# Emitting attention scores two key chunks earlier, across query-block boundaries, in a pre-norm transformer layer on eight cores

## The chip, the cores and the metric

One Trainium2 chip, eight cores. Every core runs the same program on its own batch element, and nothing is exchanged between cores. The metric is the device time of one execution in microseconds, taken on the slowest core; lower is better.

## The reference, cut to what matters

```python
# x: (8, 2048, 1024) float32; 16 heads of 64
def attn(x):
    q, k, v = (einsum('bsd,hde->bhse', x, w) + b for each of q, k, v)
    scores = softmax(einsum('bhse,bhte->bhst', q, k) / 8, axis=-1)
    att = einsum('bhst,bhte->bhse', scores, v)
    return concat_heads(att) @ wo.T + bo
def ffn(x):                       # hidden width 4096, ternary weights
    h = silu(x @ w1.T * s1) * (x @ w2.T * s2)
    h = gelu(h @ h1.T * sh1)
    h = gelu(h @ h2.T * sh2)
    return h @ w3.T * s3
x = x + attn(layernorm(x))
x = x + ffn(layernorm(x))
```

## The kernel before

A core handles 2048 tokens. The stages come one after the other: the load and the first layer norm, the projections of head pair 0 and of all V, the attention, the output projection with the second layer norm's sums, and the feed-forward part, which streams its weights through three buffers and is made of matmuls on TensorE (PE) alone, back to back. The change touches only the order of PE's instructions in the attention.

**The attention's tiling.** Two heads (64 rows each) form a pair; there are `NPAIR` = 8 pairs `j`. The 2048 queries are cut into four blocks `qq` of `TQ` = 512. `ILIST` lists the 32 pairs (j, qq), and `I` is its index: I = 4j + qq. For each I a loop runs over `TC` = 16 chunks `c` of 128 keys. So 512 chunks are worked on in all, and each has three steps:

- the score step S_c, `emit_scores` (L424, matmuls at L435): two matmuls, one per head, each on 64 rows, into half `c % 2` of the PSUM tile `ps_sc`. Its wait on `s_exp` lets it go when the exponential of the chunk two earlier is done, which frees that half;
- the exponential on ScalarE (ACT), L836: one instruction per chunk, from `ps_sc` into slot `c % 4` of `pbuf`, with the pair's bias `cneg`. It waits for the chunk's scores (`s_scx`) and for `s_att` to reach the chunk's number less three: the value step of the chunk four earlier, which read the same `pbuf` slot, must be done;
- the value step A_c, `emit_att` (L442, matmuls at L456): two matmuls, `ps_aE` and `ps_aO`, that add the chunk's values (and, in a 65th row, the sum of the exponentials) over all 16 chunks of I.

**The boundary between two I.** Each head has only one accumulator. When A_15 of I is done, VectorE (DVE) copies both out (four instructions, L194 and L820), and A_0 of I + 1 waits for the last copy through `s_dcp`.

**The order on PE** is that of the code. Before, the loop over c emits S_c, then A_(c-2). At c = 0 and 1 the value steps are A_14 and A_15 of the I before. So the order around a boundary is S_0, A_14, S_1, A_15, S_2, A_0 (with the wait), S_3, A_1 and so on: three score steps of the new I stand ahead of the wait.

**Side work** sits between the chunks by the dictionary `side`: in the first block (qq = 0) of pairs 0 to 6 four projections of the next pair (`emit_proj`, L389 to L407, 16 matmuls each, at L399) behind c = 0, 4, 8 and 12; in qq = 1 and 2 two norm products each (L496) behind c = 1 and 3; in qq = 3 one small product (L516) behind c = 1. All use the one tile `ps_x`, which DVE empties (L473 for a projection).

ACT's program is one block for each pair, and each such block begins with a load of the activation table (the rows name it ACT_TABLE_LOAD at L836). Neither ACT's, DVE's nor SyncE's program is touched by the diff.

The wait by which the score step, and the one by which the exponential, is held:

```python
                wv_ = exp0 + I * TC + c - 1      # emit_scores
                if wv_ > 0:
                    t.wait_ge(s_exp, wv_)
...
                                wv_ = att0 + I * TC + c - 3      # exponentials, ScalarE
                                if wv_ > 0:
                                    sc.wait_ge(s_att, wv_)
```

Of the kernel before, what the change touches and what calls it, by code (L numbers as in the profile page):

```python
# [16 lines left out]
TC = S // 128  # L17
# [41 lines left out]
def build_nc():  # L59
# [96 lines left out]
    with es:  # L156
# [35 lines left out]
        def vop(v, meth, *a, **kw):  # L192
            v.wait_ge(s_v, n["v"])  # L193
            getattr(v, meth)(*a, **kw).then_inc(s_v, 1)  # L194
            n["v"] += 1
            return n["v"]
# [144 lines left out]
        NI = len(ILIST)  # L341
# [27 lines left out]
        with (  # L369
# [97 lines left out]
            with nc.Block() as blk:  # L467
# [270 lines left out]
                for j in range(NPAIR):  # L738
                    I0 = 4 * j
                    jn = j + 1  # L740
                    have_next = jn < NPAIR

                    if j == NPAIR - 1:
                        @blk.gpsimd
                        def _(g):
                            g.wait_ge(s_pe, proj_pe[(NPAIR - 1, "k", 1)])
                            g.dma_start(wo_sb, wo_d).then_inc(s_wqkv, 16)

                    for qq in range(4):
                        I = I0 + qq  # L750

                        @blk.tensor
                        def _(t, j=j, qq=qq, I=I, jn=jn, have_next=have_next):
                            side = {}
                            if qq == 0 and have_next:
                                for gi, (w, hh) in enumerate(
                                        (("q", 0), ("q", 1), ("k", 0), ("k", 1))):
                                    side.setdefault(gi * 4, []).append(
                                        ("proj", jn, w, hh))
                            elif qq == 1 and have_next:  # L760
                                side[1] = [("qn", jn, 0)]
                                side[3] = [("qn", jn, 1)]
                            elif qq == 2 and have_next:
                                side[1] = [("kn", jn, 0)]
                                side[3] = [("kn", jn, 1)]
                            elif qq == 3 and have_next:
                                side[1] = [("cr", jn)]
                            for c in range(TC):
                                emit_scores(t, I, c)
                                if c <= 1 and I >= 1:  # L770
                                    emit_att(t, I - 1, TC - 2 + c)
                                if c >= 2:
                                    emit_att(t, I, c - 2)
                                for item in side.get(c, ()):
                                    kind = item[0]
                                    if kind == "v":
                                        emit_vchunk(t, item[1])
                                    elif kind == "proj":
                                        emit_proj(t, item[1], item[2], item[3])
                                    elif kind == "qn":  # L780
                                        qn_pe[(item[1], item[2])] = emit_norm(
                                            t, item[1], item[2], s2q_val[item[1]])
                                    elif kind == "kn":
                                        kn_pe[(item[1], item[2])] = emit_norm(
                                            t, item[1], item[2], s2k_val[item[1]])
                                        if item[2] == 1:
                                            pe_knrm[item[1]] = n["pe"]
                                    else:
                                        emit_crep_T(t, item[1])
                            if I == NI - 1:  # L790
                                emit_att(t, I, TC - 2, exp_wait=True)
                                emit_att(t, I, TC - 1, exp_wait=True)

                        @blk.vector
                        def _(v, j=j, qq=qq, I=I, jn=jn, have_next=have_next):
                            if qq == 0 and have_next:
                                for w, hh in (("q", 0), ("q", 1),
                                              ("k", 0), ("k", 1)):
                                    emit_evac_one(v, jn, w, hh)
                                emit_qk_tail(v, jn)  # L800
                            elif qq == 1 and have_next:
                                c_qn_V(v, jn)
                            elif qq == 2 and have_next:
                                c_kn_V(v, jn)
                            elif qq == 3 and have_next:
                                emit_cneg_V(v, jn)
                            jj, qqq = ILIST[I]
                            v.wait_ge(s_att, att0 + (I + 1) * TC)
                            for kk, ps_a in ((2 * I, ps_aE), (2 * I + 1, ps_aO)):
                                if kk >= 2:  # L810
                                    v.wait_ge(sdd[kk % 2], 16 * (kk // 2))
                                dtmp_vals[kk] = vop(
                                    v, "tensor_copy",
                                    dtmp[64:65, (kk % 2) * 1024:(kk % 2) * 1024 + TQ],
                                    ps_a[64:65, :])
                            vop(v, "tensor_copy",
                                q_sb[0:64, jj * S + qqq * TQ: jj * S + (qqq + 1) * TQ],
                                ps_aE[0:64, :])
                            v.wait_ge(s_v, n["v"])
                            v.tensor_copy(  # L820
                                q_sb[64:128, jj * S + qqq * TQ: jj * S + (qqq + 1) * TQ],
                                ps_aO[0:64, :]).then_inc(s_dcp, 1)
                            n["dcp"] += 1

                    @blk.scalar
                    def _(sc, j=j, I0=I0):
                        for qq in range(4):
                            I = I0 + qq
                            for c in range(TC):
                                if qq == 0 and c == 0:  # L830
                                    sc.wait_ge(s_cg, j + 1)
                                sc.wait_ge(s_scx, scx0 + I * TC + c + 1)
                                wv_ = att0 + I * TC + c - 3
                                if wv_ > 0:
                                    sc.wait_ge(s_att, wv_)
                                sc.activation(  # L836
                                    pbuf[:, (c % 4) * 1024:(c % 4) * 1024 + 1024],
                                    ps_sc[:, (c % 2) * 1024:(c % 2) * 1024 + 1024],
                                    AF.Exp,
                                    bias=cneg[:, j:j + 1]).then_inc(s_exp, 1)  # L840

                    if j == 0:
                        @blk.gpsimd
                        def _(g):
                            g.wait_ge(s_vt, TC)
                            g.dma_start(selpair_sb, selpair_c).then_inc(s_small, 16)

                    @blk.sync
                    def _(sy, j=j, I0=I0):
                        for qq in range(4):  # L850
                            I = I0 + qq
                            jj, qqq = ILIST[I]
                            for kk, row in ((2 * I, 2 * jj), (2 * I + 1, 2 * jj + 1)):
                                sy.wait_ge(s_v, dtmp_vals[kk])
                                if kk >= 2:
                                    sy.wait_ge(sdd[kk % 2], 16 * (kk // 2))
                                sy.dma_start(
                                    denom_sb[row:row + 1, qqq * TQ:(qqq + 1) * TQ],
                                    dtmp[64:65, (kk % 2) * 1024:(kk % 2) * 1024 + TQ]
                                ).then_inc(sdd[kk % 2], 16)  # L860
# [444 lines left out]
```

## Time and profile before

| what | value |
|---|---|
| median of 3 runs | 3685.14 us (lowest 3684.09) |
| the profiled execution | 3682.91 us |
| its span on the slowest core (core 3) | 3681.4 us |
| spans of all eight cores | 3666.0 to 3681.4 us |
| PE busy | 3320.4 us, 90% of the span |
| ACT busy | 802.2 us, 22% |
| DVE busy | 485.9 us, 13% |

The profile was taken in one execution. Its own time is 1.5 us longer than its span from the first to the last instruction, and 2.2 us under the median of the runs. A row of a timeline gives the start in microseconds, the time taken, the engine, the line, the operation and its tiles, how many instructions of one form were merged, and in brackets how long the engine had been idle and what ended that. Matmul ends are modelled.

### The profile page before, as it was taken

Reading aid. Unit: us, or ns where it says so; the run is one execution under the profiler, and the core shown is the slowest. Engines: PE = TensorE matmul, PEld = TensorE weight load, DVE = VectorE, ACT = ScalarE, POOL = GpSimd, SP = SyncE. Lnnn points to the kernel's source line nnn. Section 1 sums busy time; section 2 is a strip of 40 time slices with the busy share of each in tenths; the row PEclk is TensorE's granted clock in tenths of the full one; section 3 lists DMA queues with packets and bytes.
Section 4 is the critical chain, followed back from the end, with each engine's and each line's share of the span. In section 5 each row is a group of like instructions: output and inputs, shape, how many; then the busy total and the mean of one; then the engine's idle time right before and its main releaser. Section 6 shows DMA issues by size and latency. Waiting matters only on the chain.

```text
span 3681.4 us, 35110 instructions; the slowest of 8 cores (3666.0 to 3681.4 us)
## 1 busy us (share of the span) xinstructions
PE 3320.4 (90%) x14676; PEld 1370.5 (37%) x14676; DVE 485.9 (13%) x491; ACT 802.2 (22%) x740; POOL 151.8 (4%) x291
## 2 busy tenths in 40 slices
PE   2377888888876899999999999999999999999999
PEld 0032222222222344444444444444444444444444
DVE  0543222222143412000000000000300000000000
ACT  1105777777821210000000000012000000000000
POOL 0000000000000111000000000001100000000000
PEclk9698999999877899999999999999999999999999
DMA  7000000001014356444434444555554444344445
GB/s 160 0 1 1 1 1 1 1 1 24 1 58 140 52 75 94 79 72 79 78 71 80 74 75 80 105 114 75 76 90 80 71 78 80 69 80 78 71 86 126
DMA packets 49613, 237.41 MB, mean 64 GB/s; under 512 B 7777, under 2 KB 7842, under 8 KB 28338
## 3 DMA queue, kind: packets, MB, share of 16 engines
q0 software_dynamic: 40208, 193.08, 31.1%
q1 hardware_dynamic: 9250, 42.08, 3.3%
q8 instruction: 120, 1.97, 0.2%
q14 instruction: 35, 0.29, 0.0%
HBM read 411.19 MB, written 16.78 MB: 116 GB/s over the span
## 4 chain that ended last, share of the span: by engine, by line
PE 66%; DVE 1%; DMA 1%; ACT 0%; issue 0%; DVEq 0%; ACTq 0%; POOLq 0%
PE ps_f L1157 66%; DMA wb<-h 1%; DVE act_bf L194 1%; PE ps_m L1077 0%; PE ps_r L1081 0%; ACT hbufA L1181 0%; DVE ostg L1208 0%; ACT hbufB L1181 0%; DVEq L193 0%; ACTq L1173 0%; DVEq L1207 0%; DVEq L1205 0%; DVEq L1195 0%; DVEq L1194 0%; POOLq L1122 0%
## 5 line engine op out<-in xcount | busy, mean ns | idle before, releaser
L1157 PE MATMUL ps_f<-hbufB,wb 128*128 128x512 bf16 x5120 | 1107.7, 379 | 11.7 <-DMA wb<-h 8.7
L1157 PE MATMUL ps_f<-hbufA,wb 128*128 128x512 bf16 x4096 | 884.4, 379 | 2.9 <-ACT hbufA L1181 2.9
L1157 PEld LDWEIGHTS ps_f<-hbufB,wb 128*128 128x128 bf16 x5120 | 501.2, 98 | 618.1 <-issue 16.1
L1157 PEld LDWEIGHTS ps_f<-hbufA,wb 128*128 128x128 bf16 x4096 | 400.6, 98 | 486.6 <-issue 3.9
L836 ACT ACTIVATE pbuf<-ps_sc,cneg 128x1024 bf16<-128x1024 f32 x512 | 529.6, 1133 | 199.5 <-PE ps_sc L435 197.7
L1157 PE MATMUL ps_f<-act_bf,wb 128*128 128x512 bf16 x2048 | 451.7, 383 | 19.4 <-DVE act_bf L194 14.3
L1157 PEld LDWEIGHTS ps_f<-act_bf,wb 128*128 128x128 bf16 x2048 | 200.8, 98 | 271.6 <-issue 35.7
L456 PE MATMUL ps_aE<-pbuf,vt_sb 128*65 128x512 bf16 x512 | 221.2, 432 | 87.6 <-DVE q_sb L820 87.2
L1208 DVE SCALAR_TENSOR_TENSOR ostg<-ps_f,s_sb,x2rb 128x1024 f32<-128x1024 f32 x16 | 20.6, 1284 | 1986.7 <-PE ps_f L1157 1986.7
L1181 ACT ACTIVATE hbufB<-ps_f,sh_sb 128x1024 bf16<-128x1024 f32 x64 | 71.3, 1114 | 816.0 <-PE ps_f L1157 816.0
L1181 ACT ACTIVATE hbufA<-ps_f,sh_sb 128x1024 bf16<-128x1024 f32 x64 | 71.3, 1114 | 784.8 <-PE ps_f L1157 784.8
L435 PE MATMUL ps_sc<-q_sb,k_sb 64*128 64x512 bf16 x1024 | 212.6, 406 | 19.4 <-ACT pbuf L836 2.3
L456 PE MATMUL ps_aO<-pbuf,vt_sb 128*65 128x512 bf16 x512 | 209.9, 410 | 0.0
L435 PEld LDWEIGHTS ps_sc<-q_sb,k_sb 64*128 64x128 bf16 x1024 | 58.8, 93 | 263.9 <-issue 263.8
L456 PEld LDWEIGHTS ps_aE<-pbuf,vt_sb 128*65 128x65 bf16 x512 | 56.8, 111 | 217.1 <-issue 217.1
L1123 POOL DMA_DIRECT2D wb<-h x128 | 67.5, 528 | 1652.7 <-PE ps_f L1157 1620.7
L1197 DVE SCALAR_TENSOR_TENSOR hbufB<-ps_f,s_sb,hbufA 128x1024 bf16<-128x1024 f32 x64 | 82.2, 1284 | 341.6 <-PE ps_f L1157 341.6
L1181 ACT ACTIVATE hbufA<-ps_f,s_sb 128x1024 bf16<-128x1024 f32 x64 | 71.3, 1114 | 149.0 <-PE ps_f L1157 148.9
L1123 POOL DMA_DIRECT2D wb<-w x141 | 74.4, 528 | 690.8 <-PE ps_f L1157 690.8
L232 PE MATMUL ps_sxa<-xbuf,onescol_sb 128*1 128x512 f32 x64 | 30.3, 617 | 73.5 <-PEq L301 73.5
L1181 ACT ACT_TABLE_LOAD x4 | 5.1, 1283 | 417.7 <-PE ps_f L1157 417.7
L399 PE MATMUL ps_x<-act_bf,wqld 128*128 128x512 bf16 x256 | 66.5, 419 | 23.0 <-DVE crow L584 23.0
(96 smaller groups left out, 930.0 us busy)
## 6 DMA issues: line engine op xcount, KB each, us to landing
wb<-h POOLq DMA_DIRECT2D x128, 1024.0 KB, 8.1
wb<-w POOLq DMA_DIRECT2D x128, 256.0 KB, 3.8
wb<-w POOLq DMA_DIRECT2D x16, 1024.0 KB, 9.3
xrb<-xst SPq DMA_DIRECT2D x8, 1024.0 KB, 4.8
x2hbm<-x2buf SPq DMA_DIRECT2D x8, 1024.0 KB, 15.8
x2rb<-x2hbm SPq DMA_DIRECT2D x16, 512.0 KB, 9.8
out_fm<-ostg SPq DMA_DIRECT2D x16, 512.0 KB, 9.0
wqld<-wq POOLq DMA_DIRECT2D x1, 2048.0 KB, 16.5
```

Source lines behind the costliest of these rows:

```text
L194: getattr(v, meth)(*a, **kw).then_inc(s_v, 1)
L232: t.matmul(ps_sx[:, nn * 512:(nn + 1) * 512], onescol_sb, src[:, k * S + nn * 512: k * S + (nn + 1) * 512], start=(k == 0), stop=(k == KD ...
L399: ins = t.matmul(ps_x[:, nn * 512:(nn + 1) * 512], wsb[:, j * 1024 + k * 128: j * 1024 + (k + 1) * 128], act_bf[:, k * S + hh * 1024 + nn ...
L435: ins = t.matmul(ps_sc[:, bufo + hh * TQ: bufo + (hh + 1) * TQ], k_sb[p0:p0 + 64, j * S + c * 128: j * S + (c + 1) * 128], q_sb[p0:p0 + 64 ...
L456: ins = t.matmul(ps_a[:, :], vt_sb[:, vslot: vslot + 65], pbuf[:, sb + hh * TQ: sb + (hh + 1) * TQ], start=(c == 0), stop=(c == TC - 1))
L836: sc.activation(pbuf[:, (c % 4) * 1024:(c % 4) * 1024 + 1024], ps_sc[:, (c % 2) * 1024:(c % 2) * 1024 + 1024], AF.Exp, bias=cneg[:, j:j + ...
L1123: g.dma_start(wb[i % 3][:, 0: kc * 128], src[m]).then_inc(swl[i % 3], 16)
L1157: ins = t.matmul(ps_f[:, (i % 2) * 1024 + nn * 512:(i % 2) * 1024 + (nn + 1) * 512], wb[i % 3][:, k * 128:(k + 1) * 128], rhs[:, k * rstri ...
L1181: sc.activation(dst[:, m * THALF:(m + 1) * THALF], ps_f[:, (i % 2) * 1024:(i % 2) * 1024 + 1024], func, scale=ssb[:, m:m + 1]).then_inc(s_ ...
L1197: v.scalar_tensor_tensor(hbufB[:, m * THALF:(m + 1) * THALF], ps_f[:, (i % 2) * 1024:(i % 2) * 1024 + 1024], s2_sb[:, m:m + 1], hbufA[:, m ...
L1208: v.scalar_tensor_tensor(ostg[:, (nst % 2) * 1024:(nst % 2) * 1024 + 1024], ps_f[:, (i % 2) * 1024:(i % 2) * 1024 + 1024], s3_sb[:, m:m + ...
```

## The change

PE's loop over the chunks now starts at c = 2. The first two score steps of an I are emitted at the end of the I before (and ahead of the loop for I = 0). The value step that follows S_c is A_(c-4), and A_14 and A_15 of the I before stand behind S_2 and S_3. The side work keeps its dictionary, looked up by c - 2, so it keeps its place among the value steps. The order around a boundary becomes S_0, A_12, S_1, A_13, (next I) S_2, A_14, S_3, A_15, S_4, A_0 (with the wait), S_5, A_1: five score steps of the new I stand ahead of the wait. No wait value, buffer or instruction count is changed.

```diff
-                            for c in range(TC):
+                            if I == 0:
+                                emit_scores(t, 0, 0)
+                                emit_scores(t, 0, 1)
+                            for c in range(2, TC):
                                 emit_scores(t, I, c)
-                                if c <= 1 and I >= 1:
-                                    emit_att(t, I - 1, TC - 2 + c)
-                                if c >= 2:
-                                    emit_att(t, I, c - 2)
-                                for item in side.get(c, ()):
+                                if c == 2 and I >= 1:
+                                    emit_att(t, I - 1, TC - 2)
+                                elif c == 3 and I >= 1:
+                                    emit_att(t, I - 1, TC - 1)
+                                if c >= 4:
+                                    emit_att(t, I, c - 4)
+                                for item in side.get(c - 2, ()):
                                     kind = item[0]
-                                    if kind == "v":
-                                        emit_vchunk(t, item[1])
-                                    elif kind == "proj":
+                                    if kind == "proj":
...
-                            if I == NI - 1:
+                            if I < NI - 1:
+                                emit_scores(t, I + 1, 0)
+                                emit_att(t, I, TC - 4)
+                                emit_scores(t, I + 1, 1)
+                                emit_att(t, I, TC - 3)
+                            else:
+                                emit_att(t, I, TC - 4)
+                                emit_att(t, I, TC - 3)
                                 emit_att(t, I, TC - 2, exp_wait=True)
                                 emit_att(t, I, TC - 1, exp_wait=True)
```

PE's rows at the start of the attention, before the change: ps_sc is the score tile, ps_x the projection's, ps_aE and ps_aO the accumulators of the two heads.

```order
L435 MATMUL ps_sc<-q_sb,k_sb 128x512 [waits s_qk]
L435 MATMUL ps_sc<-q_sb,k_sb 128x512
L399 MATMUL ps_x<-act_bf,wqld 128x512 [waits s_xe]
L399 MATMUL ps_x<-act_bf,wqld 128x512 x15
L435 MATMUL ps_sc<-q_sb,k_sb 128x512 x2
L435 MATMUL ps_sc<-q_sb,k_sb 128x512 [waits s_exp]
L435 MATMUL ps_sc<-q_sb,k_sb 128x512
L456 MATMUL ps_aE<-pbuf,vt_sb 65x512 [waits s_vt]
L456 MATMUL ps_aO<-pbuf,vt_sb 65x512
```

And the same place after the change:

```order
L435 MATMUL ps_sc<-q_sb,k_sb 128x512 [waits s_qk]
L435 MATMUL ps_sc<-q_sb,k_sb 128x512 x3
L435 MATMUL ps_sc<-q_sb,k_sb 128x512 [waits s_exp]
L435 MATMUL ps_sc<-q_sb,k_sb 128x512
L399 MATMUL ps_x<-act_bf,wqld 128x512 [waits s_xe]
L399 MATMUL ps_x<-act_bf,wqld 128x512 x15
L435 MATMUL ps_sc<-q_sb,k_sb 128x512 [waits s_exp]
L435 MATMUL ps_sc<-q_sb,k_sb 128x512
L435 MATMUL ps_sc<-q_sb,k_sb 128x512 [waits s_exp]
L435 MATMUL ps_sc<-q_sb,k_sb 128x512
L456 MATMUL ps_aE<-pbuf,vt_sb 65x512 [waits s_vt]
L456 MATMUL ps_aO<-pbuf,vt_sb 65x512
```

Before, three score steps (two rows each) stand ahead of the first value step and one ahead of the first projection; now it is five and three. From here on every value step and every side product has two score steps more ahead of it.

PE's rows where pair 1 follows pair 0, before the change. The branch (L752) is the end of one I's block of code; the row that also waits for `s_qk` is S_0 of the new pair:

```order
L456 MATMUL ps_aO<-pbuf,vt_sb 65x512
L752 UNCONDITIONAL_BRANCH
L435 MATMUL ps_sc<-q_sb,k_sb 128x512 [waits s_qk,s_exp]
L435 MATMUL ps_sc<-q_sb,k_sb 128x512
L456 MATMUL ps_aE<-pbuf,vt_sb 65x512
L456 MATMUL ps_aO<-pbuf,vt_sb 65x512
L399 MATMUL ps_x<-act_bf,wqld 128x512 [waits s_xe]
```

And the same place after the change:

```order
L435 MATMUL ps_sc<-q_sb,k_sb 128x512 [waits s_qk,s_exp]
L435 MATMUL ps_sc<-q_sb,k_sb 128x512
...
L435 MATMUL ps_sc<-q_sb,k_sb 128x512 [waits s_exp]
L435 MATMUL ps_sc<-q_sb,k_sb 128x512
L456 MATMUL ps_aE<-pbuf,vt_sb 65x512
L456 MATMUL ps_aO<-pbuf,vt_sb 65x512
L752 UNCONDITIONAL_BRANCH
L435 MATMUL ps_sc<-q_sb,k_sb 128x512 [waits s_exp]
L435 MATMUL ps_sc<-q_sb,k_sb 128x512
L456 MATMUL ps_aE<-pbuf,vt_sb 65x512
L456 MATMUL ps_aO<-pbuf,vt_sb 65x512
L399 MATMUL ps_x<-act_bf,wqld 128x512 [waits s_xe]
```

Before, the projection follows S_0 and A_14; now S_0 and S_1 have moved ahead of the branch, and S_2, which waits for the exponential of chunk 0 of the new pair, stands ahead of the projection.

## Rows read from the trace of the kernel before

**Rows 1.** The page, first line, and the granted TensorE clock in 40 slices, tenths.
```profile
span 3681.4 us, 35110 instructions; the slowest of 8 cores (3666.0 to 3681.4 us)
...
PEclk9698999999877899999999999999999999999999
```

**Rows 2.** Stage table, attention: us, busy of PE, PEld, DVE, ACT, POOL; clock, DMA, GB/s.
```profile
291.00:1030.00 739.00, 631.93 (x2562) 183.03 (x2560) 179.32 (x243) 538.76 (x520) 0.55 (x1) 0.92 0.02 4
```

**Rows 3.** The page's groups: exponentials and first value matmuls; busy, mean ns | idle, releaser.
```profile
L836 ACT ACTIVATE pbuf<-ps_sc,cneg 128x1024 bf16<-128x1024 f32 x512 | 529.6, 1133 | 199.5 <-PE ps_sc L435 197.7
...
L456 PE MATMUL ps_aE<-pbuf,vt_sb 128*65 128x512 bf16 x512 | 221.2, 432 | 87.6 <-DVE q_sb L820 87.2
```

**Rows 4.** Timeline, 904.5 to 905.5 us: a chunk within a block.
```profile
903.59 2.16 ACT L836 ACTIVATE pbuf<-ps_sc,cneg 128x1024 bf16<-128x1024 f32 x2
...
904.90 0.39 PE L435 MATMUL ps_sc<-q_sb,k_sb 64*128 64x512 bf16 x2
...
905.22 0.41 PE L456 MATMUL ps_aE<-pbuf,vt_sb 128*65 128x512 bf16 x1
...
905.46 0.38 PE L456 MATMUL ps_aO<-pbuf,vt_sb 128*65 128x512 bf16 x1
```

**Rows 5.** Timeline, 905.5 to 906.5 us: the next chunk.
```profile
904.59 2.17 ACT L836 ACTIVATE pbuf<-ps_sc,cneg 128x1024 bf16<-128x1024 f32 x2
...
905.90 0.39 PE L435 MATMUL ps_sc<-q_sb,k_sb 64*128 64x512 bf16 x2
```

**Rows 6.** Timeline, 903 to 935 us: the boundaries ahead of and behind I = 26.
```profile
907.47 0.38 PE L456 MATMUL ps_aO<-pbuf,vt_sb 128*65 128x512 bf16 x1
...
908.09 0.69 DVE L194 COPY dtmp<-ps_aE 1x512 f32<-1x512 f32 x1 [11.64 <-PE ps_aO L456]
...
911.29 0.38 PE L456 MATMUL ps_aE<-pbuf,vt_sb 128*65 128x512 bf16 x1 [2.60 <-DVE q_sb L820]
...
911.82 0.39 PE L435 MATMUL ps_sc<-q_sb,k_sb 64*128 64x512 bf16 x2
...
912.36 1.11 ACT L836 ACTIVATE pbuf<-ps_sc,cneg 128x1024 bf16<-128x1024 f32 x1 [2.40 <-PE ps_sc L435]
...
913.59 0.61 PE L435 MATMUL ps_sc<-q_sb,k_sb 64*128 64x512 bf16 x2
...
914.56 0.63 PE L456 MATMUL ps_aO<-pbuf,vt_sb 128*65 128x512 bf16 x1
...
915.12 0.61 PE L435 MATMUL ps_sc<-q_sb,k_sb 64*128 64x512 bf16 x2
...
927.86 0.38 PE L456 MATMUL ps_aO<-pbuf,vt_sb 128*65 128x512 bf16 x1
...
932.04 0.38 PE L456 MATMUL ps_aE<-pbuf,vt_sb 128*65 128x512 bf16 x1 [3.17 <-DVE q_sb L820]
```

**Rows 7.** Timeline, 474 to 500 us: projections in the first block of pair 2.
```profile
493.04 0.39 PE L435 MATMUL ps_sc<-q_sb,k_sb 64*128 64x512 bf16 x2
...
493.59 4.13 ACT L836 ACTIVATE pbuf<-ps_sc,cneg 128x1024 bf16<-128x1024 f32 x4 [3.64 <-PE ps_sc L435]
...
494.85 0.39 PE L435 MATMUL ps_sc<-q_sb,k_sb 64*128 64x512 bf16 x2
...
496.63 3.62 PE L399 MATMUL ps_x<-act_bf,wkld 128*128 128x512 bf16 x16
```

**Rows 8.** The same timeline: the start of pair 2 on ACT.
```profile
477.99 1.28 ACT L836 ACT_TABLE_LOAD   x1
479.28 1.11 ACT L836 ACTIVATE pbuf<-ps_sc,cneg 128x1024 bf16<-128x1024 f32 x1
...
481.44 0.39 PE L435 MATMUL ps_sc<-q_sb,k_sb 64*128 64x512 bf16 x2
```

**Rows 9.** Stage table of short stretches, columns as in Rows 2.
```profile
902.90:906.90 4.00, 3.76 (x16) 1.04 (x17) 0.00 (x0) 4.00 (x5) 0.00 (x0) 1.00 0.00 0
...
911.30:916.50 5.20, 5.20 (x18) 1.06 (x18) 2.74 (x5) 2.84 (x3) 0.00 (x0) 0.67 0.00 0
...
416.50:425.00 8.50, 5.78 (x26) 1.41 (x24) 5.19 (x7) 5.74 (x7) 0.00 (x0) 1.00 0.01 2
```

## The prediction

> **What bounds the kernel now.** I read the page's first lines first: the slowest core's span is 3681.4 us, and the clock line shows TensorE at or near full speed but for the attention's slices and those ahead of them [rows 1]. The stage table comes next: the attention, 291 to 1030 us, is 739 us, with PE busy for 632 and ACT for 539 [rows 2]. Since the change moves PE instructions in this stage alone, and the stages behind it start when it ends, what it adds or saves there goes whole into the time.
>
> Then I asked which wait ends last inside the stage. Within a block it is ACT that is never idle: 4.00 us busy of 4.00 (first row of [rows 9]). One exponential starts 1.00 us after the other (903.59, then 904.59), and a queued one takes 1.16 [rows 4, 5]. PE keeps up: a score step at 904.90, its value step at 905.22 and 905.46, the next score step at 905.90, with a gap of 0.06 us. The groups say where ACT does wait: 197.7 us for PE's scores, and PE 87.2 us for DVE's copy of the accumulators [rows 3]. The boundary shows both: A_15 ends at 907.47 + 0.38 = 907.85, A_0 of the next I starts at 911.29, and the exponential of chunk 3 at 912.36 [rows 6]. So the stage is 512 exponentials of 1.00 us, plus what ACT loses at 31 boundaries, at 28 projections, and at 8 table loads.
>
> **The change part by part.** *The loop it closes.* The exponential of chunk c has always waited for A_(c-4), which read its slot of pbuf. Before, PE has done that step two chunks earlier, and the wait costs nothing. Now A_(c-4) stands directly behind S_c on PE. And S_c itself waits for the exponential of c - 2. So there is a loop over two chunks: exponential c - 2, score step c, value step c - 4, exponential c. Its length from rows:
> - exponential: 1.11 us alone (at 912.36) [rows 6] to 1.16 queued [rows 4];
> - its end to the score step: 905.90 - (903.59 + 2.16) = 0.15 [rows 4, 5];
> - start of the score step to the end of the value step: 905.46 + 0.38 - 904.90 = 0.94 [rows 4];
> - end of a value step to the exponential it frees. The trace before has no such wait. Nearest rows: the score step's end to its exponential, 912.36 - (911.82 + 0.39) = 0.15, and a value step's end to DVE's copy, 908.09 - 907.85 = 0.24 [rows 6]. Below it could be near nothing, since ACT has one wait less to pass behind it. I take 0.12, near the first.
>
> The sum is 2.32 to 2.37, so 1.16 us for a chunk in place of 1.00; the bounds of the last term (0 and 0.24) give 1.10 and 1.25. ACT then idles a little in each pair of chunks. Behind ACT's wait only the next exponential is queued; behind PE's, the value step whose end that exponential needs, so neither engine can run ahead to make it good.
>
> *The boundary.* The wait for DVE is not shortened: A_15 and A_0 are again two steps apart, with one score step between them. In its place ACT has one exponential more done, and S_4 is in PSUM. Counted from the start of A_0, after the change: A_0 ends at 0.62 (905.46 + 0.38 - 905.22) [rows 4], exponential 4 starts at 0.74, S_5 at 0.53 (911.82) [rows 6], exponential 5 at 1.74. S_6 waits for exponential 4 until 0.74 + 1.11 + 0.15 = 2.00. By then the clock is low, as before: score steps at 913.59 and 915.12, 1.53 us for a chunk, and 914.56 + 0.63 - 913.59 = 1.60 from a score step's start to its value step's end [rows 6] (clock 0.67 in the second row of [rows 9]). So exponential 6 starts at 3.72; S_7 is held by PE itself until 3.53, and exponential 7 starts at 5.25, exponential 8 at 6.25. Eleven more chunks of 1.16 lead to exponential 3 of the next I, at 19.0, and A_15 ends 0.12 ahead of it, at 18.9. Before, A_15 ended at 927.86 + 0.38 - 911.29 = 16.95 [rows 6]. The DVE part behind it is the same in both. That is **1.95 us for each of the 25 blocks without projections: 49 us**.
>
> *The projections.* They keep their place among the value steps. Before, the score step behind one starts at 493.04, its exponential 0.55 later, the third score step at 494.85, 1.81 after the first, and the next projection at 496.63 [rows 7]. Now the first exponential waits for the value step too: 0.94 + 0.12 = 1.06 in place of 0.55, and the third score step waits for it. That moves the rest by 0.5 us. After the fourth projection five score steps lead to A_15, and the fifth goes through the loop once more: 0.8. So (3 x 0.5 + 0.8) x 7 = **16 us**.
>
> *The table load.* Each pair's first exponential stands behind a load of 1.28 us [rows 8]. Before, the load lay under a projection: S_1 came at 481.44, long after that exponential's end at 480.39. Now S_2, which waits for this exponential, stands ahead of the projection. PE waits for the load (1.3) and the loop's own slack (0.3): 6 x 1.6, and 1.3 for pair 7, which has no projection: **11 us**. Pair 0 pays nothing.
>
> *The clock.* Behind each wait on DVE the granted clock falls for two chunks or so. After the change the neighbourhood of that wait is less dense: about 0.2 us idle in each chunk ahead of it, and 0.6 between A_1 and S_6. A low chunk costs 1.53 - 1.16 = 0.37 us. The floor is nothing; two more low chunks at all 31 waits would be 23 us. I take two at every second one: **12 us**. A stretch with a wait of the same kind and no fall exists too, 416.5 to 425 us at clock 1.00 (third row of [rows 9]), so the fall depends on how the wait lies. The Trainium skill (TensorE: Matmul & The Clock Gate, "A second HAM failure mode: psum-queue depth-cycling") reports a kernel in which PE's short idles between groups, as it went round its PSUM buffers, made the clock swing between half and full. Here the stretch with PE 3.76 of 4.00 us busy kept 1.00, so no row bears that out yet. [...]
>
> **Sum.** 49 + 16 + 11 + 12 = 88 us. The profiled execution took 3682.9 us, so 3770.9; it lies 2.2 us under the median of the runs, so I forecast 3773. With the pace at 1.10 the sum falls by some 23 us, with 1.25 it grows by some 32, and the clock's term moves it by -12 to +11. The forecast's own range is 3745 to 3805.
>
> **The rivals.**
> 1. *The loop is shorter than its rows.* Matmul ends are modelled, and a value step may signal earlier than its modelled end: its two matmuls start only 0.24 us apart but are shown as 0.38 to 0.41 long. With 0.2 us off the loop the pace is 1.06, so about a third of the first two terms is left, and the table's with half the clock's: 22 + 11 + 6 = 39, that is 3724, within 2%. Against it: the score step's exponential starts 0.15 behind its modelled end, not at it.
> 2. *Faster: the deeper lead pays.* While DVE copies, ACT has one exponential more, and the first one behind the wait starts 0.74 after A_0 in place of 912.36 - 911.29 = 1.07. If chunks kept 1.00, each boundary would gain 1.00 + 0.33 us: 31 x 1.33 = 41, that is 3644. It decides at a loop of 2.00 us: only if the value step's end comes no later than the ACT slot does this hold. The rows give 2.32; 0.32 would have to be wrong.
> 3. *The clock stays low.* PE's busy share within blocks drops from 0.94 to about 0.81. If that brings the fall seen behind the waits [rows 6, 9], chunks go at 1.53: some 400 of them at 0.37 more, 148 us on top of 88, so 3921. For it: the clock falls at nearly every boundary now. Against: a stretch with 5.78 of 8.50 us busy kept 1.00 (third row of [rows 9]).
>
> **How the numbers follow.** Forecast 0.74, rival 1 0.15, rival 2 0.04, rival 3 0.07. Two per cent, about what a measurement here can tell, is 74 us: slower begins at 3759. Some 0.07 of the forecast's range lies below it. Slower: 0.67 + 0.07 = 0.74. Rival 2's gain is 1.1%, so it counts as the same but for its far end, 0.01: same 0.25, faster 0.01. The range leaves out rival 3, rival 2 and the lower half of rival 1: 3730 to 3825.
>
> **What would show it.** In the changed profile: exponentials in blocks spaced in pairs, some 1.00 and 1.3 us apart; the group of exponentials idle for PE's value steps (L456) and no longer mainly for score steps; PE idle before L435, released by the exponential, where it was 0.06 us; the wait for DVE's copy still near 87 us over 31 times; exponential 4 within 0.8 us of A_0's start; the stretch from A_0 to A_15 near 18.9 us; a wait of PE at each pair's start for the exponential behind the table load; and all behind the attention as long as it was. Wrong: exponentials still 1.00 us apart in blocks (the loop does not bind), PE idle in blocks without ACT as its releaser, or the clock line at 5 or 6 across the attention.

## The result

The changed kernel's median is 3775.24 us (lowest 3772.93), against 3684.11 us for the kernel before in the same comparison. The ratio is 1.0233, with a 95% interval of 1.02 to 1.0267. The forecast was 3773 us. The profiled execution took 3775.03 us, with a span of 3773.5 us on core 1; that is 92.1 us over the span of before. In some executions the cores of one die ran at a lower granted clock and took longer; ratios leave them out (but for one execution of the kernel before at 3726.79 us, which counts in the 1.0233 and is why it lies under the ratio of the two medians, 1.0247), and where a kernel below had many of them I use its ratio and its lowest time, not its median.

The stage table of the changed kernel (columns as in [rows 2]):

```profile
291.00:1121.00 830.00, 652.54 (x2562) 187.51 (x2562) 180.91 (x246) 560.72 (x520) 0.55 (x1) 0.90 0.02 3
1121.00:3773.50 2652.50, 2558.99 (x11664) 1141.22 (x11664) 212.07 (x148) 240.57 (x208) 143.56 (x272) 0.98 0.45 83
```

The attention is 830 us where it was 739 [rows 2]. What lies behind it takes 2652.5 us; before it was 3681.4 - 1030 = 2651.4. The loss is in the attention, and there PE's granted clock is 0.90 (it was 0.92). Taken exactly, from the first exponential to the last value step, the attention is 88.4 us longer; the other 3.7 of the 92.1 us lie ahead of and behind it, where the eight cores of one execution differ by up to 12 us.

The page's groups for the exponentials, the value matmuls, the score matmuls and the query projections (busy, mean ns, then idle ahead of them and its main releaser). They answer to [rows 3]; the exponentials' line is L846 now:

```profile
L846 ACT ACTIVATE pbuf<-ps_sc,cneg 128x1024 bf16<-128x1024 f32 x512 | 551.1, 1111 | 266.4 <-PE ps_aO L456 253.0
...
L456 PE MATMUL ps_aE<-pbuf,vt_sb 128*65 128x512 bf16 x512 | 225.2, 440 | 87.5 <-DVE q_sb L830 87.5
...
L435 PE MATMUL ps_sc<-q_sb,k_sb 64*128 64x512 bf16 x1024 | 215.2, 411 | 88.4 <-ACT pbuf L846 79.7
...
L399 PE MATMUL ps_x<-act_bf,wqld 128*128 128x512 bf16 x256 | 73.7, 453 | 23.0 <-DVE crow L584 23.0
```

And two lines of the page of before:

```profile
L435 PE MATMUL ps_sc<-q_sb,k_sb 64*128 64x512 bf16 x1024 | 212.6, 406 | 19.4 <-ACT pbuf L836 2.3
...
L399 PE MATMUL ps_x<-act_bf,wqld 128*128 128x512 bf16 x256 | 66.5, 419 | 23.0 <-DVE crow L584 23.0
```

Four things stand in these lines. ACT's idle time has grown from 199.5 to 266.4 us, and its releaser has changed from the score step to the value step (`ps_aO`). PE now waits 79.7 us for ACT ahead of its score steps, where the trace before had 2.3. And PE's wait for DVE's copy is what it was, 87.5 us against 87.6. The fourth was a surprise: a matmul of the query projections takes 453 ns on average, against 419 before.

A stretch within a block, from the changed kernel's timeline, answers to [rows 4, 5]:

```profile
976.16 0.39 PE L435 MATMUL ps_sc<-q_sb,k_sb 64*128 64x512 bf16 x2
976.20 2.12 ACT L846 ACTIVATE pbuf<-ps_sc,cneg 128x1024 bf16<-128x1024 f32 x2 [0.18 <-PE ps_aO L456]
...
976.73 0.38 PE L456 MATMUL ps_aO<-pbuf,vt_sb 128*65 128x512 bf16 x1
...
977.46 0.39 PE L435 MATMUL ps_sc<-q_sb,k_sb 64*128 64x512 bf16 x2 [0.35 <-ACT pbuf L846]
...
978.02 0.38 PE L456 MATMUL ps_aO<-pbuf,vt_sb 128*65 128x512 bf16 x1
978.46 0.39 PE L435 MATMUL ps_sc<-q_sb,k_sb 64*128 64x512 bf16 x2
978.50 2.12 ACT L846 ACTIVATE pbuf<-ps_sc,cneg 128x1024 bf16<-128x1024 f32 x2 [0.18 <-PE ps_aO L456]
```

This is the loop. A row with x2 holds two instructions; the first exponential of the one at 976.20 takes 1.11 and ends at 977.31. The score step follows at 977.46, 0.15 on. Its value step ends at 978.02 + 0.38 = 978.40, and the exponential that needs it starts at 978.50, 0.10 on. 978.50 - 976.20 = 2.30 us for two chunks, 1.15 for one.

A boundary, from the same kernel, answers to [rows 6]:

```profile
967.15 0.38 PE L456 MATMUL ps_aE<-pbuf,vt_sb 128*65 128x512 bf16 x1 [2.60 <-DVE q_sb L830]
...
967.84 1.11 ACT L846 ACTIVATE pbuf<-ps_sc,cneg 128x1024 bf16<-128x1024 f32 x1 [2.92 <-PE ps_aO L456]
```

PE waits 2.60 us for DVE, as before. Exponential 4 starts 0.69 us behind A_0, and it is A_0 that releases it.

The start of pair 2 answers to [rows 7, 8]; the stage table's row for the projection is below it:

```profile
496.96 1.28 ACT L846 ACT_TABLE_LOAD   x1
...
498.26 2.12 ACT L846 ACTIVATE pbuf<-ps_sc,cneg 128x1024 bf16<-128x1024 f32 x2
499.51 0.39 PE L435 MATMUL ps_sc<-q_sb,k_sb 64*128 64x512 bf16 x2 [1.48 <-ACT pbuf L846]
...
500.33 5.27 PE L399 MATMUL ps_x<-act_bf,wqld 128*128 128x512 bf16 x16
```

```profile
500.30:505.60 5.30, 5.30 (x19) 1.98 (x17) 0.00 (x0) 1.19 (x2) 0.00 (x0) 0.68 0.01 3
```

PE stands 1.48 us for the exponential behind the table load. Then the 16 matmuls of the projection take 5.27 us where a projection took 3.62 [rows 7], at a mean granted clock of 0.68. All six first projections behind a pair's start took 3.62 us before; now five take 4.87 to 5.30, and the sixth, of pair 6, still 3.62, though the wait ahead of it is as long:

```profile
925.56 0.39 PE L435 MATMUL ps_sc<-q_sb,k_sb 64*128 64x512 bf16 x2 [1.52 <-ACT pbuf L846]
...
926.34 3.62 PE L399 MATMUL ps_x<-act_bf,wqld 128*128 128x512 bf16 x16
```

### The profile page after: what moved, and what is told of

The parts are those of the page before. It is cut to its first block, busy times and chain, and to the rows that moved or that the text cites. A ratio compares the mean times of both kernels' runs of the same rounds, so it can differ in the third digit from the quotient of the medians.

```text
span 3773.5 us, 35110 instructions; the slowest of 8 cores (3760.1 to 3773.5 us)
## 1 busy us (share of the span) xinstructions
PE 3343.0 (89%) x14676; PEld 1375.1 (36%) x14676; DVE 485.9 (13%) x491; ACT 823.6 (22%) x740; POOL 151.9 (4%) x291
## 4 chain that ended last, share of the span: by engine, by line
PE 65%; DVE 1%; DMA 1%; ACT 0%; issue 0%; DVEq 0%; ACTq 0%; POOLq 0%
PE ps_f L1167 64%; DMA wb<-h 1%; DVE act_bf L194 1%; PE ps_r L1091 0%; PE ps_m L1087 0%; ACT hbufA L1191 0%; DVE ostg L1218 0%; ACT hbufB L1191 0%; DVEq L193 0%; ACTq L1183 0%; DVEq L1217 0%; DVEq L1215 0%; DVEq L1205 0%; DVEq L1204 0%; POOLq L1132 0%
## 5 line engine op out<-in xcount | busy, mean ns | idle before, releaser
L846 ACT ACTIVATE pbuf<-ps_sc,cneg 128x1024 bf16<-128x1024 f32 x512 | 551.1, 1111 | 266.4 <-PE ps_aO L456 253.0
L456 PE MATMUL ps_aE<-pbuf,vt_sb 128*65 128x512 bf16 x512 | 225.2, 440 | 87.5 <-DVE q_sb L830 87.5
L435 PE MATMUL ps_sc<-q_sb,k_sb 64*128 64x512 bf16 x1024 | 215.2, 411 | 88.4 <-ACT pbuf L846 79.7
L399 PE MATMUL ps_x<-act_bf,wqld 128*128 128x512 bf16 x256 | 73.7, 453 | 23.0 <-DVE crow L584 23.0
```

The source lines that it names most:

```text
L399: ins = t.matmul(ps_x[:, nn * 512:(nn + 1) * 512], wsb[:, j * 1024 + k * 128: j * 1024 + (k + 1) * 128], act_bf[:, k * S + hh * 1024 + nn ...
L435: ins = t.matmul(ps_sc[:, bufo + hh * TQ: bufo + (hh + 1) * TQ], k_sb[p0:p0 + 64, j * S + c * 128: j * S + (c + 1) * 128], q_sb[p0:p0 + 64 ...
L456: ins = t.matmul(ps_a[:, :], vt_sb[:, vslot: vslot + 65], pbuf[:, sb + hh * TQ: sb + (hh + 1) * TQ], start=(c == 0), stop=(c == TC - 1))
L846: sc.activation(pbuf[:, (c % 4) * 1024:(c % 4) * 1024 + 1024], ps_sc[:, (c % 2) * 1024:(c % 2) * 1024 + 1024], AF.Exp, bias=cneg[:, j:j + ...
```

## The experiments

There are eight kernels, one of them timed twice. Each is compared with the kernel before, timed beside it on the same chip; the changed kernel was not timed again, so a difference from its 3775.24 us crosses two comparisons, and I give the stage's length from the traces (first exponential to last value step) beside it where it matters. The theory is called *the loop*: a value step directly behind the score step, in the four-slot `pbuf`, makes each exponential wait for work that PE starts only after the exponential of two chunks earlier. The main rival is that the order or its depth costs by itself.

### One score step more ahead, not two

```diff
-                            for c in range(2, TC):
+                            for c in range(1, TC):
                                 emit_scores(t, I, c)
...
-                                if c >= 4:
-                                    emit_att(t, I, c - 4)
+                                if c >= 3:
+                                    emit_att(t, I, c - 3)
```

> One score step more ahead instead of two: S_c, then A_(c-3); pbuf keeps four slots. Theory (the loop): the exponential of c needs A_(c-4), which PE has done before S_c, so the loop of 2.3 us over two chunks is open and exponentials in blocks go back to 1.00 us. The wait for DVE keeps its distance of one score step, so nothing is gained there; the score step that waits for the exponential behind the table load stands behind the projection again. Expected 3684 to 3692 us, against 3684 before and 3775 changed. Rival (the depth itself costs, by a looser PE and a lower clock, in proportion): half the loss, near 3730. Rival (a deeper lead pays at the boundary, my own rival 2: 1.0 to 1.3 us each of 31 waits): 3645 to 3653.

Measured: 3686.65 us (3684.24 to 3687.91), ratio 0.9997 (0.9986 to 1.0007). The whole loss is gone with half the depth, so it does not go with the depth. The boundary gains nothing either, as rival 2 of the prediction had it for a deeper lead.

### The changed order with five slots

```diff
-                sb = (c % 4) * 1024
+                sb = ((I * TC + c) % 5) * 1024
...
-                                wv_ = att0 + I * TC + c - 3
+                                wv_ = att0 + I * TC + c - 4
```

The slot that the exponential writes changes in the same way, and `dtmp` shrinks to make room.

> The changed order of PE exactly, with five slots in pbuf instead of four (the space is taken from dtmp, of which only half was used), and the exponential's wait loosened by one chunk to match. Theory (the loop): the exponential of c now needs A_(c-5), done before S_c; pace 1.00 again, A_15 to A_0 as before, and only the table load's 11 us (PE waits for the first exponential of a pair ahead of the projection) remains: 3695, within 3688 to 3705. Rival (the order itself costs: PE less dense, clock lower): stays above 3750. Rival 2 of the prediction (deeper lead pays when the pace is 1.00): 3684 - 41 + 11 = 3654.

Measured: ratio 1.0027 (1.0013 to 1.0042), lowest 3696.29 us. PE's order is the changed one to the instruction. One slot more, and 76 to 81 us of the 86 to 91 are gone (the lower figures by the ratio 1.0233, the upper by 1.0247). What remains is 10 to 14 us, as expected of the table load.

### The old order with two slots

```diff
-                sb = (c % 4) * 1024
+                sb = ((I * TC + c) % 2) * 1024
...
-                                wv_ = att0 + I * TC + c - 3
+                                wv_ = att0 + I * TC + c - 1
```

> The order of before exactly, with only two slots in pbuf and the exponential's wait set to match (it needs A_(c-2), which stands directly behind S_c). Theory (the loop): the same loop of 2.3 us over two chunks with none of the change's order: the terms of blocks, projections and part of the clock, without the table load: 3684 + 49 + 16 + 6 to 12 = 3755 to 3761, within 3745 to 3770; exponentials in blocks 1.0 and 1.3 us apart. Rival (order and depth cost, not the slots): 3684, no change from before.

Measured: 3758.09 us, ratio 1.0186 (1.0157 to 1.0216). The loss appears without the changed order. Its timeline within a block:

```profile
899.09 10.31 ACT L836 ACTIVATE pbuf<-ps_sc,cneg 128x1024 bf16<-128x1024 f32 x9
...
901.50 0.39 PE L435 MATMUL ps_sc<-q_sb,k_sb 64*128 64x512 bf16 x2 [0.21 <-ACT pbuf L836]
...
902.65 0.39 PE L435 MATMUL ps_sc<-q_sb,k_sb 64*128 64x512 bf16 x2 [0.20 <-ACT pbuf L836]
```

Nine exponentials take 10.31 us: (10.31 - 1.11) / 8 = 1.15 us from one to the next. Here they are evenly spaced, not in pairs, but two of them still take 2.30. My expectation had the pairs; the pace does not depend on how the loop's slack is divided.

### The changed order with the first projection ahead of S_2

```diff
+                            first = side.pop(0, ())
+                            for item in first:
+                                emit_proj(t, item[1], item[2], item[3])
                             for c in range(2, TC):
                                 emit_scores(t, I, c)
```

> The changed kernel, with the first projection of each pair emitted ahead of S_2 instead of behind A_14. Theory (table load): PE no longer stands idle for the exponential behind the load, 1.3 to 1.6 us in six pairs: 8 to 10 us less than the changed kernel, 3766; PE's wait for ACT ahead of the projection gone. Rival (that wait only takes the place of another one, the projection being followed by the wait for DVE anyway): 3775, no change.

Measured: 3756.61 us, ratio 1.0184 (1.0164 to 1.0204): 18.6 us less than the changed kernel, twice what I expected. The stage in the traces is 808.4 us against 827.3, 18.9 less. The page's group of query projections shows the second half:

```profile
L399 PE MATMUL ps_x<-act_bf,wqld 128*128 128x512 bf16 x256 | 66.1, 417 | 23.0 <-DVE crow L584 23.0
```

Their busy time is 66.1 us, and it was 73.7 in the changed kernel: the 7.6 us that the low clock added to these matmuls are gone together with the wait.

### Both costs taken away

This kernel has the five slots and the projection ahead of S_2, in the changed order otherwise.

> Five slots as in the run of the changed order, and the first projection of a pair ahead of S_2. Both of the costs named are taken away and the order is otherwise the changed one. Theory (loop and table load are all there is): 3684 within 5 us. Rival (something else in the order costs, such as the boundary): above 3692. Rival (deeper lead pays once both are gone): below 3675.

Measured: 3685.86 us, ratio 0.9996 (0.9983 to 1.0008). Within that interval, the loop and the first score step behind the table load are all there is. From the five slots alone to this one the ratio falls by 0.0031, 11 us. And a lead of four score steps, with nothing to spoil it, gains nothing over a lead of two.

### Two score steps between A_15 and A_0

In the exponentials' order, A_15 moves back as far as the score steps move forward, and one score step always lies between A_15 and A_0. This kernel separates the two. It has four slots.

```diff
-                                    side.setdefault(gi * 4, []).append(
+                                    side.setdefault((1, 5, 8, 12)[gi], []).append(
...
+                            nxa = 0
                             for c in range(TC):
                                 emit_scores(t, I, c)
                                 if c <= 1 and I >= 1:
                                     emit_att(t, I - 1, TC - 2 + c)
-                                if c >= 2:
-                                    emit_att(t, I, c - 2)
+                                if c >= 4 - 1:
+                                    emit_att(t, I, nxa)
+                                    nxa += 1
+                                if c in (9,):
+                                    emit_att(t, I, nxa)
+                                    nxa += 1
```

`nxa` counts the value steps of I that have been emitted: they start behind S_3, and one extra at c = 9 brings the distance back to two.

> Four pbuf slots. A_14 and A_15 of an I stay behind S_0 and S_1 of the next, as before the change, but S_2 and S_3 both stand ahead of A_0 (before: S_2 alone), and the value steps run three behind until one extra at c = 9 brings them back to two. The first projection of a pair stands behind A_15, where PE waits for DVE otherwise. Theory: what counts at the boundary is the number of score steps between A_15 and A_0, not the lead; one more of them gives ACT 1.0 us of work at each of 31 waits, 31 us, and the projection under the wait saves most of 3.1 us in 7 pairs, 20 us: 3684 - 51 = 3633, within 3620 to 3650. Rival (a saved ACT slot is given back, because PE bounds the block from A_0 to A_15): gain under 25 us, above 3660.

Measured: 3651.36 us, ratio 0.9907 (0.9887 to 0.9926). It is faster than the kernel before by 33 to 36 us and not 51, just outside the range of the theory (3620 to 3650) and short of the rival's (above 3660). Its timeline at a boundary with a norm product shows part of what was missed:

```profile
613.64 0.38 PE L456 MATMUL ps_aE<-pbuf,vt_sb 128*65 128x512 bf16 x1 [1.98 <-DVE q_sb L824]
...
614.88 0.81 PE L496 MATMUL ps_x<-q2buf,onescol_bf 128*1 128x512 bf16 x2 [0.65 <-DVE crow L509]
...
616.39 1.12 ACT L840 ACTIVATE pbuf<-ps_sc,cneg 128x1024 bf16<-128x1024 f32 x1 [3.07 <-PE ps_sc L435]
```

The second norm product now stands between A_0 and S_4. It waits 0.65 us for DVE's reduce of the first. The exponential of chunk 4 starts 616.39 - 613.64 = 2.75 us behind A_0, where that of chunk 3 started 1.07 behind it before [rows 6].

### The second norm product moved

```diff
-                                side[3] = [("qn", jn, 1)]
+                                side[5] = [("qn", jn, 1)]
...
-                                side[3] = [("kn", jn, 1)]
+                                side[5] = [("kn", jn, 1)]
```

> The early kernel with four slots, with one thing moved: in the two blocks of a pair that have norm products, the second product stands behind c = 5 and no longer between A_0 and S_4, where PE waited 0.65 us for DVE's reduce of the first and then did it at the low clock. Theory: 14 blocks get the 1.0 us that the other boundaries got: 3651 - 14 = 3637, within 3630 to 3643. Rival (the boundary itself gives less than one chunk, the norm has no part in it): 3651.

Measured: lowest 3635.61 us, another at 3636.73 and a third at 3661.7; the ratio's interval is wide, 0.9892 (0.985 to 0.9934), and does not separate this kernel from the one it comes from. The lowest time is 13.6 us under that kernel's lowest (3649.17), and against the kernel before beside each it is 11.5 us under. The traces agree: on core 3 the stage is 686.5 us against 700.2. The expected 14 us is there.

### Three score steps between A_15 and A_0, six slots

The condition `c >= 4 - 1` becomes `c >= 5 - 1`, there is one value step extra at c = 9 and one at c = 13, `pbuf` has six slots, and the norm product is moved as above.

> As the kernel with two score steps between A_15 and A_0, but with six pbuf slots and three (S_2, S_3, S_4), catching up at c = 9 and 13. Theory: a further 1.0 us at each of 31 waits, less where PE becomes the bound (its own work in a block and the 3.5 us wait come close to 18 us): 3600 to 3615. Rival (PE bounds the block already): no better than the kernel with two, within 5 us.

Measured: lowest 3607.11 us, the next 3742.99, and no ratio. The same kernel was timed again:

> The early kernel with six slots and three score steps between A_15 and A_0, timed again for an interval. Theory: 3607, within 3600 to 3612. Rival (PE bounds the block already with two score steps): 3637, as the kernel with four slots and the norm moved.

Measured: ratio 0.9787 (0.9766 to 0.9808), lowest 3605.40 us. This version beats the kernel before by 2.1% and the changed one by 4.4%. Against the version with two score steps (3635.61) it is 30.2 us less, 0.97 for each of 31 waits, as if each score step placed there gave ACT nearly a whole exponential. Part of it may be the clock's: on core 3 the granted clock is at its lower level for 61 us of the stage, and for 85 in the version with two. Its boundary:

```profile
508.37 0.39 PE L435 MATMUL ps_sc<-q_sb,k_sb 64*128 64x512 bf16 x2 [0.80 <-ACT pbuf L840]
...
509.55 0.38 PE L456 MATMUL ps_aE<-pbuf,vt_sb 128*65 128x512 bf16 x1 [0.79 <-DVE q_sb L824]
...
510.62 1.11 ACT L840 ACTIVATE pbuf<-ps_sc,cneg 128x1024 bf16<-128x1024 f32 x1 [0.39 <-PE ps_sc L435]
```

And its groups:

```profile
L840 ACT ACTIVATE pbuf<-ps_sc,cneg 128x1024 bf16<-128x1024 f32 x512 | 533.4, 1115 | 112.2 <-PE ps_sc L435 110.0
...
L456 PE MATMUL ps_aE<-pbuf,vt_sb 128*65 128x512 bf16 x512 | 212.0, 414 | 22.8 <-DVE q_sb L824 22.4
```

ACT's idle time at that boundary is 0.39 us where it was 2.40 [rows 6], and its sum is 112.2 us where it was 199.5 [rows 3].

## Why the prediction was right, point by point

**The bound and the loop: right.** Step by step the loop measured 1.11, 0.15, 0.94 and 0.10 us. I had 1.11 to 1.16, 0.15, 0.94, and 0.12 for the one term that no row before showed. The pace is 1.15, and I took 1.16. The experiments show the cause from both sides: a fifth slot removes all but 10 to 14 us of the loss in the changed order, and two slots bring some 70 us to the old one, whose PE order is unchanged.

**The terms of the sum.** I added up A_0's start to A_15's end in both traces (core 3 before, core 1 after), from the instructions' own starts. The stage, from its first exponential to the last value step, is 738.9 us before and 827.3 after, 88.4 more. It divides so (the parts are rounded):

| part | before, us | after, us | more | forecast |
|---|---|---|---|---|
| 18 blocks with neither a projection nor a pair's start in them | 303.2 | 341.6 | 38.4 | 35 (18 x 1.95) and clock |
| the block at whose end pair 7 starts | 16.4 | 20.7 | 4.3 | 2 (1.95), table 1.3, and clock |
| 6 blocks at whose end the next pair's first projection lies | 119.9 | 150.9 | 31.0 | 12 (6 x 1.95), table 10, and clock |
| 7 blocks with three projections | 185.7 | 197.0 | 11.3 | 16 |
| start of pair 0 to A_0 | 5.1 | 8.5 | 3.5 | 0 |
| 31 stretches from A_15's end to A_0's start | 108.6 | 108.6 | 0 | 0 |

By terms that is 53 us for the 25 blocks without projections, clock included (forecast 49 and 12), 11 for the projections (16) and 24 for the table load (11). The forecast's sum was 88. That it comes out to the microsecond is luck, for the terms are off in both directions:
- *The boundary wait* is unchanged, 108.6 us in both: right.
- *The blocks* lose 2.13 us each and not 1.95. From A_0 to A_15 they take 18.98 us on average, and 18.9 was forecast; before they took 16.84, a little less than the one block that I had read, 16.95.
- *The clock* was put too high. I had 31 more chunks at the low clock. Counted by the value steps that take over 0.55 us, the 25 blocks have 67 of them where they had 48: 19 more, at 0.37 us 7 us in place of 12.
- *The projections* were put too high, 16 where 11.3 was measured. From the end of a pair's second projection on, each step came as forecast: 0.49, 0.49 and 0.78 us more, where I had 0.5, 0.5 and 0.8. The stretch from A_0 to the end of the second projection, for which I had charged 0.5 a pair, costs nothing: over the seven pairs it is 51.9 us after and 52.8 before, when three of those projections ran partly at the low clock for 4.4 us or more.
- *The table load* was the term that failed in size: 11 us forecast, some 24 measured. The six blocks lose 31.0 - 6 x 2.13 = 18.2 us by it, pair 7's block 2.2, and pair 0 3.5. With the projection ahead of S_2 these six blocks are 17.7 us shorter in the trace, and pair 0's start 1.7. I had priced PE's wait alone, by rows at the full clock, and put the clock's term on value and score steps at 0.37 us a chunk. But the wait stands ahead of a projection, and where the clock falls there, 16 dense matmuls take 5.27 us and not 3.62. The six first projections together take 29.5 us where they took 21.7, and these 7.8 us are the part that I had left out; the 10.4 that remain are near my 9.6. With five slots the same wait costs 11 us.
- *"Pair 0 pays nothing"* was wrong: S_2's wait for exponential 0 stands ahead of its first projection too, and PE waits 2.45 us there.

**Rival 1** (a shorter loop) fell: the value step's end to its exponential is 0.10 us and not less than nothing. **Rival 3** (the clock stays low) fell as well. The changed kernel's stage table within a block has PE 8.35 of 10 us busy at clock 1.00:

```profile
974.00:984.00 10.00, 8.35 (x36) 2.27 (x34) 0.00 (x0) 9.28 (x9) 0.00 (x0) 1.00 0.01 2
```

Over the whole stage the granted clock is at its lower level for 157 us, and it was for 116 before. In the changed kernel each of these stretches begins during a wait of PE of 1.4 us or more, or within 1.3 us of its end. So the case in which the Trainium skill reports a clock that swings between half and full with short idles (TensorE: Matmul & The Clock Gate, "A second HAM failure mode: psum-queue depth-cycling") is not what this trace shows within a block, for idles of 0.35 us. **Rival 2** was wrong in its mechanism, not only unlikely. I let the lead gain 1.33 us at each boundary if the loop were open. It is open with three steps of lead, and with four and five slots, and both gain nothing (ratios 0.9997 and 0.9996). The reason is in the order: in a stream that ACT paces, A_15 stands behind a later score step, so it ends later by as much as the lead grew. The traces show it. I counted the exponentials of the next I that had begun when A_15 ended, and when A_0 began:

| kernel | A_15's end | A_0's start |
|---|---|---|
| before (lead of two) | 2 | 3 |
| lead of three | 3 | 4 |
| lead of four, five slots (with the projection behind or ahead of S_2) | 4 | 5 |
| changed | 4 | 4 |
| two score steps between A_15 and A_0 | 2 | 4 |
| three | 2 | 5 |

The first four rows hold at 30 or 31 of the 31 boundaries, the last two at the 24 where no new pair starts. With the loop open, the lead moves both counts alike, and one exponential begins during DVE's copy whatever the lead. In the changed kernel none does, since the exponential that would needs A_0; ACT's idle time there is 2.92 us and was 2.40. Only score steps between A_15 and A_0 give ACT more work during the copy.

**What stays open.** The clock's part in the blocks is a count of slow value steps at a price from rows of before; no run changed the clock alone. Nor was it tried alone how much of the early versions' gain comes from the first projection lying under the wait for DVE. The traces give a measure: in the version with two score steps, the six blocks in question and the stretches behind them are together 23 us shorter than before, where one exponential each would be 6. Part of the gain may also lie in the clock: its lower level lasts 116 us of the stage before and 61 in the last version (both on core 3).

## What to carry to other kernels

When a producer is moved ahead of its consumer in one in-order stream, count the buffer slots against the new distance: with n slots, the step that frees a slot must stand ahead of the step whose result goes into it. A distance equal to n closes a loop through both engines; here that loop was longer than two exponentials (2.30 us against 2.00), and so it cost. A deeper lead alone does not hide a stall at a block's end; what hides it is independent work placed between the last step of one block and the first of the next. And look at what stands directly behind a new wait: ahead of a dense run of matmuls it can cost more than its own length (here a wait of 1.5 us cost 3.0 for each of six pairs).

## What the runs showed of the hardware that I had not expected

- An idle of 1.48 us ahead of a projection, behind pauses of 0.35 us, was followed by a fall of the granted clock (0.68 in the mean over 500.3 to 505.6 us) and a projection of 5.27 us in place of 3.62. The clock fell to its lower level (1.2 of 2.4 GHz) and came back within the projection. This happened at five of the six pair starts with a projection. At the sixth an idle of 1.52 us, behind pauses of 0.17 and 0.24 us, was followed by no fall. The waits that I had read before were of 2.6 to 3.2 us.
- The same loop of 2.30 us runs in two ways: exponentials 1.01 and 1.29 us apart, or 1.15 and 1.15. Both cost the same.
- An exponential that waited for a value step began 0.10 us behind that step's modelled end, so for this estimate those ends could be used as they stand.
